# Two consecutive rows per partition in one block of 4 MB, five buffers, alphas and bias rows loaded in 16 pieces

### Which function is being tuned?

```python
def _L0_rec_ref(X, alphas, bias):
    xa = X @ alphas
    val = X * xa[:, None]
    return val + bias + X
```

### Which lines change?

A block is now 256 rows: each partition holds two consecutive rows of X, 32 KB in one piece, so there are 64 loads and 64 stores of 4 MB, and five buffers. VectorE takes both dots of a block, then both scales, and the store of the block follows the second scale; the dot of the next block comes no longer between. The rows alphas and bias are loaded in 16 pieces of 1 KB each, both by ScalarE's queue, into the first partition of the fifth buffer, so the first load into that buffer waits until the bias has been spread. 64 blocks are 12 rounds of five and a tail of four.

```diff
-    SLOTS = 8
-    ROUNDS = TILES // SLOTS
+    R = 2
+    BLOCKS = ROWS // (P * R)
+    SLOTS = 5
...
-    x_tiles = X.rearrange("(t p) d -> t p d", p=P)
+    x_blocks = X.rearrange("(t p r) d -> t p (r d)", p=P, r=R)
+    alphas_dram = alphas.rearrange("(o k d) -> o k d", o=1, k=SPRAY)
...
+    alphas_row = x[SLOTS - 1][0:1, 0:D]
+    bias_row = x[SLOTS - 1][0:1, D:2 * D]
...
-            sp.dma_start(alphas_row[:], alphas_dram).then_inc(row_loaded[0], 16)
-            for s in range(SLOTS):
+            for s in range(SLOTS - 1):
                 load(s, s)
+            sp.wait_ge(bias_spread, BANKS)
+            load(SLOTS - 1, SLOTS - 1)
             with sp.Fori(1, ROUNDS) as r:
                 for s in range(SLOTS):
                     sp.wait_ge(x_stored[s], r * 16)
                     load(r * SLOTS + s, s)
...
+            def rows(first, s):
+                take_dot(s, 0, first)
+                for j in range(R):
+                    if j < R - 1:
+                        take_dot(s, j + 1, first + j + 1)
+                    dve.wait_ge(gain_ready, first + j + 1)
+                    scale(s, j)
+
+            for s in range(1, SLOTS):
+                dve.wait_ge(x_loaded[s], 16)
+                rows(s * R, s)
...
-            act.dma_start(bias_row[:], bias_dram).then_inc(row_loaded[1], 16)
+            act.dma_start(alphas_row.rearrange("o (k d) -> o k d", k=SPRAY), alphas_dram).then_inc(row_loaded[0], 16)
+            act.dma_start(bias_row.rearrange("o (k d) -> o k d", k=SPRAY), bias_dram).then_inc(row_loaded[1], 16)
...
+            def rows(b, first, s):
+                for j in range(R):
+                    act.wait_ge(dot_done, first + j + 1)
+                    add_one(s * R + j)
+                act.wait_ge(scaled, first + R)
+                store(b, s)
```

More of the change, by code:

```diff
@@ L13, in rec_kernel @@
     ROWS, D = X.shape
-    TILES = ROWS // P
-    SLOTS = 8
-    ROUNDS = TILES // SLOTS
+    R = 2
+    BLOCKS = ROWS // (P * R)
+    SLOTS = 5
+    ROUNDS = BLOCKS // SLOTS
+    TAIL = BLOCKS - ROUNDS * SLOTS
     BANK = 512
     BANKS = D // BANK
-    x_tiles = X.rearrange("(t p) d -> t p d", p=P)
-    out_tiles = out.rearrange("(t p) d -> t p d", p=P)
-    alphas_dram = alphas.rearrange("(o d) -> o d", o=1)
-    bias_dram = bias.rearrange("(o d) -> o d", o=1)
+    SPRAY = 16
+    x_blocks = X.rearrange("(t p r) d -> t p (r d)", p=P, r=R)
+    out_blocks = out.rearrange("(t p r) d -> t p (r d)", p=P, r=R)
+    alphas_dram = alphas.rearrange("(o k d) -> o k d", o=1, k=SPRAY)
+    bias_dram = bias.rearrange("(o k d) -> o k d", o=1, k=SPRAY)
     with ExitStack() as ctx:
@@ L30, in sem @@
             return ctx.enter_context(nc.semaphore(name))
-        x = [sb(f"x{s}", [P, D]) for s in range(SLOTS)]
         alphas_all = sb("alphas_all", [P, D])
+        x = [sb(f"x{s}", [P, R * D]) for s in range(SLOTS)]
+        ones = sb("ones", [1, P])
         products = sb("products", [P, D])
[L35 to L39, removed]
+        dot = sb("dot", [P, SLOTS * R])
+        gain = sb("gain", [P, SLOTS * R])
+        alphas_row = x[SLOTS - 1][0:1, 0:D]
+        bias_row = x[SLOTS - 1][0:1, D:2 * D]
         bias_all = ctx.enter_context(nc.psum_tensor("bias_all", [P, D], fp32))
@@ L68, in _ @@
                     load(r * SLOTS + s, s)
+            for s in range(TAIL):
+                sp.wait_ge(x_stored[s], ROUNDS * 16)
+                load(ROUNDS * SLOTS + s, s)
         @block.tensor
@@ L103, in _ @@
             dve.wait_ge(x_loaded[0], 16)
-            take_dot(0, None)
+            take_dot(0, 0, None)
             dve.wait_ge(bias_spread, BANKS)
-            with dve.Fori(0, ROUNDS - 1) as r:
-                for s in range(SLOTS):
[L109 to L119, removed]
+            take_dot(0, 1, 1)
+            for j in range(R):
+                if 0 < j < R - 1:
+                    take_dot(0, j + 1, j + 1)
+                dve.wait_ge(gain_ready, j + 1)
+                scale(0, j)
@@ new lines, in rows @@
+            def rows(first, s):
[8 more added lines that the diff above has]
+                rows(s * R, s)
+            with dve.Fori(1, ROUNDS) as r:
+                for s in range(SLOTS):
+                    dve.wait_ge(x_loaded[s], r * 16 + 16)
+                    rows(r * (SLOTS * R) + s * R, s)
@@ L121, in _, with add_one @@
+            for s in range(TAIL):
+                dve.wait_ge(x_loaded[s], ROUNDS * 16 + 16)
+                rows((ROUNDS * SLOTS + s) * R, s)
         @block.scalar
         def _(act):
[L123 to L127, removed]
-            act.dma_start(bias_row[:], bias_dram).then_inc(row_loaded[1], 16)
+            def add_one(k):
+                nc.scalar.activation(gain[:, k:k + 1], dot[:, k:k + 1], ACT.Copy, bias=1.0).then_inc(gain_ready, 1)
@@ L133, in _ @@
                 nc.scalar.copy(alphas_all[:, c], bias_all[:, c]).then_inc(alphas_copied, 1)
-            act.wait_ge(dot_done, 1)
-            add_one(0)
-            with act.Fori(0, ROUNDS - 1) as r:
+            def rows(b, first, s):
+                for j in range(R):
+                    act.wait_ge(dot_done, first + j + 1)
+                    add_one(s * R + j)
+                act.wait_ge(scaled, first + R)
+                store(b, s)
+            for s in range(SLOTS):
+                rows(s, s * R, s)
+            with act.Fori(1, ROUNDS) as r:
                 for s in range(SLOTS):
[L138 to L141, removed]
+                    rows(r * SLOTS + s, r * (SLOTS * R) + s * R, s)
+            for s in range(TAIL):
+                rows(ROUNDS * SLOTS + s, (ROUNDS * SLOTS + s) * R, s)
             for s in range(SLOTS):
[L143 to L150, removed]
+                act.wait_ge(x_stored[s], (ROUNDS + (1 if s < TAIL else 0)) * 16)
 def kernel(**inputs):
```

21 lines of the change are left out of this document (14 added, 7 removed).

### What does the profiler show before the change?

The page is one execution under the profiler, slowest core; times in us unless marked ns, Lnnn a source line. Parts: engine busy times, 40 slices in busy tenths (PEclk is TensorE's granted clock), DMA queues, the critical chain, the costliest instruction groups (busy, mean ns, idle before and its releaser), DMA issues.

```text
span 1256.1 us, 1763 instructions
## 1 busy us (share of the span) xinstructions
PE 27.6 (2%) x32; PEld 10.5 (1%) x32; DVE 1127.0 (90%) x385; ACT 31.9 (3%) x137; POOL 0.2 (0%) x4
## 2 busy tenths in 40 slices
PE   8000000000000000000000000000000000000000
PEld 3000000000000000000000000000000000000000
DVE  1999999999998999899989999899989999899984
ACT  1000000000000000000000000000000000000000
POOL 0000000000000000000000000000000000000000
DMA  9899999999999999999999999999999999999999
GB/s 390 362 434 430 430 434 430 430 433 431 429 434 431 429 434 430 430 433 431 430 433 431 429 434 430 430 434 430 430 433 431 429 434 430 430 434 430 430 432 388
DMA packets 36870, 536.94 MB, mean 427 GB/s; under 512 B 4098, under 2 KB 4098, under 8 KB 4098
## 3 DMA queue, kind: packets, MB, share of 16 engines
q1 hardware_dynamic: 18434, 268.46, 50.1%
q10 hardware_dynamic: 18434, 268.46, 49.9%
HBM read 268.47 MB, written 268.44 MB: 427 GB/s over the span
## 4 chain that ended last, share of the span: by engine, by line
DMA 69%; DVE 19%; issue 8%; PE 2%; DVEq 0%; SPq 0%; ACTq 0%
DMA out_y<-x 50%; DMA x<-in_r_X 19%; DVE products L93 11%; DVE x L98 8%; PE bias_all L77 1%; PE bias_all L84 1%; DVEq L25 0%; DMA alphas_row<-in_L_rec_alphas 0%; SPq L59 0%; ACTq L127 0%; DVEq L92 0%; DVEq L107 0%
## 5 line engine op out<-in xcount | busy, mean ns | idle before, releaser
L93 DVE SCALAR_TENSOR_TENSOR products<-x,alphas_all 128x4096 f32<-128x4096 f32 x128 | 566.0, 4422 | 110.1 <-DMA x<-in_r_X 83.5
L98 DVE SCALAR_TENSOR_TENSOR x<-x,gain,bias_all 128x4096 f32<-128x4096 f32 x128 | 572.8, 4475 | 0.0
L124 ACT ACTIVATE gain<-dot 128x1 f32<-128x1 f32 x128 | 26.0, 203 | 1184.8 <-DVE products L93 1184.8
L77 PE MATMUL bias_all<-alphas_row,ones 1*128 1x512 f32 x16 | 14.0, 1064 | 4.0 <-DMA alphas_row<-in_L_rec_alphas 4.0
L84 PE MATMUL bias_all<-bias_row,ones 1*128 1x512 f32 x16 | 13.9, 1056 | 0.0
L93 DVE DVE_READ_ACCUMULATOR products<-x,alphas_all 128x1 f32 x128 | 10.4, 81 | 0.0
L84 PEld LDWEIGHTS bias_all<-bias_row,ones 1*128 1x128 f32 x16 | 5.3, 332 | 8.3 <-issue 7.8
L77 PEld LDWEIGHTS bias_all<-alphas_row,ones 1*128 1x128 f32 x16 | 5.1, 329 | 11.3 <-issue 11.3
L133 ACT COPY alphas_all<-bias_all 128x512 f32<-128x512 f32 x8 | 4.7, 586 | 11.4 <-PE bias_all L77 11.4
L133 ACT ACT_TABLE_LOAD x1 | 1.3, 1283 | 1.3 <-PEq L159 1.3
L101 DVE MEMSET ones<- 1x128 f32 x1 | 0.2, 165 | 0.8 <-PEq L159 0.8
## 6 DMA issues: line engine op xcount, KB each, us to landing
x<-in_r_X SPq DMA_DIRECT2D x128, 2048.0 KB, 15.7
out_y<-x ACTq DMA_DIRECT2D x128, 2048.0 KB, 43.1
alphas_row<-in_L_rec_alphas SPq DMA_DIRECT2D x1, 16.0 KB
bias_row<-in_L_rec_bias ACTq DMA_DIRECT2D x1, 16.0 KB
```

The costliest lines, as they stand in the source:

```text
L77: nc.tensor.matmul(bias_all[:, c], ones[:], alphas_row[:, c], start=True, stop=True).then_inc(alphas_spread, 1)
L93: nc.vector.scalar_tensor_tensor(products[:], x[s][:], 1.0, alphas_all[:], ALU.mult, ALU.mult, accum_out=dot[:, s:s + 1]).then_inc(dot_don ...
L98: nc.vector.scalar_tensor_tensor(x[s][:], x[s][:], gain[:, s:s + 1], bias_all[:], ALU.mult, ALU.add).then_inc(scaled, 1)
L124: nc.scalar.activation(gain[:, s:s + 1], dot[:, s:s + 1], ACT.Copy, bias=1.0).then_inc(gain_ready, 1)
```

### What were the times without the change?

| what | before |
|---|---|
| time, median of 3 runs | 1258.51 us (1257.43 to 1258.93) |
| span of the profiled execution | 1256.1 us |
| VectorE busy | 1127.0 us (90%) |
| TensorE, ScalarE busy | 27.6 us, 31.9 us |
| moved by DMA | 536.94 MB, mean 427 GB/s |
| DMA packets | 36870, of them 4098 under 512 B |
| load of a tile, issue to landing (median) | 15.7 us |
| store of a tile, issue to landing (median) | 43.1 us |

### What was predicted before the run?

The prediction took the DMA engines to bound the kernel; from 1258.5 us it took off 2.7 us for the smaller hole and 2 us for fewer small packets, giving 1254 us, range 1247 to 1259 us.

### What happened to the run time?

Faster: a run takes 0.64% less time than it did.

| what | before | after |
|---|---|---|
| time, median of 5 runs | 1258.51 us (1257.43 to 1259.13) | 1250.3 us (1249.44 to 1250.5) |
| ratio to before, 95% interval | | 0.9936 (0.9924 to 0.9947) |
| span of the profiled execution | 1256.1 us | 1248.5 us |

The change took 8.2 us off, 0.6%. All ratios leave out one run of the last experiment that took 1302.1 us where the other five of its kernel took 1252.8 to 1254.5 us.

A forecast was written before the change was run, and what follows sets the result against it.

The forecast's parts named there:

- DMA bounds both kernels: Steady stretch: DMA share 1.01 at 431 GB/s; a block takes DMA 19.5 us, VectorE 17.8 us, so DMA sets the pace.
- The hole at 40 us closes, with one gap of 2 us left: 2.7 us saved: Around the first store: five blocks load for 49 us, so about 2 us are lost instead of 4.7, saving 2.7 us.
- the ramp of 3 us at the start: Start of the kernel: about 3 us where the DMA engines are not full, counted as not moving.
- Half of the small packets may lift the rate, about 2 us: All transfers: half as many transfers mean half of the 4098 small packets, which may lift the rate, about 2 us saved.
- Slower, if the queued stores don't cover VectorE's last 17.8 us: End of the kernel: queued stores covering only half would lose some 9 us, giving 1265 us; chance of slower 0.09.
- the three stores that the prediction expected in the queue: End of the kernel: about three stores queued, 29 us, covering the 17.8 us of VectorE's last block.
- The alphas come 1 to 2 us later: Start of the kernel: the alphas compete with the loads and may come 1 to 2 us later, hidden by longer loading.

The follow-up runs named there:

- the last experiment: The changed kernel with each load and store issued as two transfers of 2 MB, even and odd partitions, 32 KB pieces kept; 1253.22 us, ratio 0.9963.

### Why was the prediction right, and which term was too small?

The kernel took 1250.3 us where 1254 us were forecast, inside the range. The main cause is a higher steady DMA rate: with 4 MB transfers of 32 KB pieces the bytes of a block take 19.392 us instead of 19.470, and over 64 blocks that is 5.0 of the 8.2 us (good to about 1 us). The second is the start, 2.8 us, where the fifth buffer closes most of a hole. The higher rate would not have paid without the buffer space: with four buffers of 4 MB it was just as high (433 GB/s), but more was lost at the start and at the end than it gave, and the kernel took 1259.8 us.

**DMA bounds both kernels.** Right. VectorE's operations kept their length (4424 and 4475 ns) and VectorE waited 73.8 us for loads after the change, 83.5 us before.

**The hole at 40 us closes, with one gap of 2 us left: 2.7 us saved.** Right in mechanism, and nearly in size. The first store went out at 44.14 us, still under the loads, and the one gap stands at 60 to 70 us (347 GB/s, about 2 us). Between 40 and 70 us this saved 2.2 us. The prediction let the ramp of 3 us at the start stand; it became 0.9 us shorter, with the first load issued at 0.74 us instead of 1.15. Over the first 100 us, 1.2 MB more were moved, 2.8 us.

**Half of the small packets may lift the rate, about 2 us.** This is the term that was mis-sized: the rate gave 5.0 us. The 2 us were a guess, worked out from no row. The prediction counted only the small packets, one per transfer and engine, and left out that the data packets also halve, from 32768 of 16 KB to 16384 of 32 KB. Both have a price. With 16 KB pieces again, in the same 4 MB transfers, 3.9 us came back; with twice the transfers, 32 KB pieces kept, 3.4 us came back. Each is uncertain by some 2 us, so both are there. By the distance between stores the 5.0 us divide about evenly: 2.6 us for the pieces, 2.4 us between two kernels with 16 KB pieces of which one has twice the transfers. A finer division stays open. With rows next to each other and pieces of 4 KB the kernel took 1282.7 us at 422 GB/s, so the packet price is not only a matter of how far apart the rows lie.

The kept traces also hold the time of each packet, and they show the packet price directly. Between 400 and 1200 us a data packet of 32 KB took 1213 ns (median), one of 16 KB 611 ns, one of 8 KB 309 ns and one of 4 KB 159 ns. Two packets of half the size thus take 7 to 9 ns longer than one. Not all of this reaches the rate (0.040 us a block for 16 packets more on an engine is 2.5 ns each); the busy share, which rises from 1.00 to 1.02 as the pieces get smaller, says that packets of one engine overlap a little.

The Trainium skill, in "DMA: Bandwidth & Descriptors", section "Where 436 GB/s comes from", puts the ceiling of the 16 ports at 435.2 GB/s. The traces agree: 8.3886 MB in 19.392 us are 432.6 GB/s, and no stretch of 100 us or more that was read here shows over 435 (slices of 31 us on the profile's page go up to 436). By that, an estimate from the Trainium skill's figure, still larger pieces could raise the steady rate by 0.6% at most. The same page of the Trainium skill, in "Rules for kernel authors", advises against splitting a transfer into disjoint partition halves, since both share the same engines. The run with even and odd partitions in two transfers agrees, and shows that it costs: 3.4 us, uncertain by 2.3.

**Slower, if the queued stores don't cover VectorE's last 17.8 us.** This did not happen with five buffers, where a store waits 52.4 us to land, 2.7 blocks of work, close to the three stores that the prediction expected in the queue. VectorE began the last block at 1212.8 us, its store went out at 1230.5 us, and the DMA engines stayed full between. It did happen with four buffers: the DMA engines stood still for about 4 us near the end. The margin that the prediction counted on was one buffer.

**The alphas come 1 to 2 us later.** Wrong, in the kernel's favour. They came 0.8 us earlier: TensorE started on them at 3.21 us, before at 4.02 us. Nor did they come in the 16 pieces of the source: the trace holds one packet of 16 KB for each row.

Buffers and block size have to be read together:

| | 2 MB a transfer | 4 MB a transfer |
|---|---|---|
| 16 MB of buffers | 1258.5 us | 1259.8 us |
| 20 MB of buffers | 1253.3 us | 1250.3 us |

The larger transfer alone loses a little, the buffer space alone gains 5.2 us, and in 20 MB the larger transfer gains some 3 us more. (The column of 4 MB also has pieces of 32 KB in place of 16 KB, and VectorE's other order of work.) What larger blocks win in rate they partly lose at the start: over the first 100 us the ten small buffers moved 417 GB/s, the five large ones 409.

### What carries over to other kernels?

In a kernel whose DMA engines are full, longer contiguous pieces and fewer transfers can still raise the rate by some tenths of a per cent, as they did here from 16 to 32 KB and from 2 to 4 MB; measure it by the distance between stores over a long stretch, not by a rate in whole GB/s. A larger block needs buffer space in proportion: count the blocks queued for storing when the last load lands, and compare their transfer time with the compute time of one block. When a change alters block size and buffer space together, run the two alone before crediting either.

### What did the runs show of the hardware that was not expected?

- A DMA share of 1.00 to 1.02 does not mean one rate. With the engines full in every run, the steady rate went from 433 (32 KB pieces) over 431 (16 KB, 2 MB transfers) and 427 (8 KB, 1 MB transfers) to 422 GB/s (4 KB, 2 MB transfers).
- A row viewed as 16 pieces was still moved as one packet of 16 KB: the queue holds two packets for each row load, one of data and one small.
- With queues full, each further transfer cost some 20 to 30 ns on every engine beyond its data: 27 ns by the times of the run with even and odd partitions apart (3.4 us for 128 transfers, uncertain by 2.3 us), 19 ns by the distance between stores with 16 KB pieces (0.038 us for two).
- A data packet has a small fixed part: 1213 ns for 32 KB, but 611 ns for 16 KB, 309 for 8 KB and 159 for 4 KB, so two halves take 7 to 9 ns longer than the whole.
